# A loop over four turns written out, with constant wait values and without the steps of a ninth sequence

## The chip, the cores and the metric

One core of one Trainium2 chip runs the kernel. The metric is the device time of one execution in microseconds (us), as the median of several runs. TensorE (PE) multiplies matrices and loads its weights (PEld), VectorE (DVE) and ScalarE (ACT) work on tiles, GpSimd (POOL) and SyncE (SP) issue DMA transfers. Each engine runs its own instructions in order. They meet at semaphores: an instruction raises one when it is done, another waits until it has reached a value.

## The reference

An input of 8 sequences, each of 512 tokens by 128 features, goes through four layers. Every layer adds an attention and a feed-forward part, each on a normalised copy of x:

```
x = x + L0_attn(layernorm(x))   # rotary, linear attention
x = x + L0_ffn(layernorm(x))    # one of 8 experts for each token
x = x + L1_attn(layernorm(x))   # 16 heads, softmax
x = x + L1_ffn(layernorm(x))    # causal attention, gated ffn, 2 of 8 experts
x = x + L2_attn(layernorm(x))   # 8 heads, causal, linear
x = x + L2_ffn(layernorm(x))    # shared expert and 4 of 16
x = x + L3_attn(layernorm(x))   # 16 heads, softmax
x = x + L3_ffn(layernorm(x))    # 2 of 8 experts of width 256
```

No sequence depends on another.

## The kernel before

The eight sequences run as two streams with a set of tiles each. Stream 0 takes sequences 0 to 3 and stream 1 sequences 4 to 7, one of each in a turn; there are four turns (`TURNS`). For every engine the program of one sequence is a generator, `stream(i, when)`, that yields after each step; a step is a piece of work whose position on the five engines corresponds. `advance` writes out the next steps of a generator. `run_turn` takes a step of one stream and a step of the other in alternation, so that each engine's order is fixed, and the second stream lags 20 steps (`LAG`) behind the first. A turn starts with the first stream 20 steps ahead. It writes the rest of the first stream's sequence beside the second stream's sequence, and then, beside the last 20 steps of the second stream, the first 20 steps of the first stream's next sequence: its input load (line 465), two layernorms, the first attention and the routing of the first feed-forward part. `begin_turns` writes the first 20 steps of the very first sequence ahead of the loop.

On every engine the loop is a hardware loop, `Fori(0, TURNS)`: its body, one turn, stands in the program once, and its counter is a register. Semaphores are never reset; they count on over the turns. A sequence raises each semaphore by a fixed total, `EVENTS[name]`, so a wait inside the loop asks for

```
return (turn + self.stream) * EVENTS[name] + (count - self.stream * EVENTS[name])
```

(`Count.value`), which is computed into a register by register operations on the waiting engine. Ahead of the loop the turn is a plain number, and the waits there ask for constants. An instruction carries one wait; further waits of the same instruction stand on an instruction in front of it, a separate semaphore instruction or one of the register operations.

As the body is the same on every turn, the last turn also writes the first 20 steps of a next sequence. They load row 4 of the input into stream 0's tile and work on it; nothing of them is stored.

The last part of a sequence is `ffn("moe3")`, 16 blocks (two for each of 8 experts). For TensorE a block is the gate matmul (into bank 0), the up matmul (bank 2) and the out matmul of the block before (bank 3), each f32 of 512 columns in two passes, and in every second block, ahead of the gate, a bf16 matmul that broadcasts the expert's weights (bank 1). ScalarE takes the tanh of the gate (line 585), VectorE multiplies (line 830, which frees the gate's bank; line 839, which makes the operand of out and frees the up bank) and, in the blocks with a broadcast, weights the operand of up first (line 827). Line 836 is the wait for up and line 838 the wait for an operand buffer, both in front of line 839. Line 1110 adds the result to x, SyncE stores x (line 485), waits for the landing (line 488), and then loads the stream's next input (line 465). TensorE's first matmul of a sequence waits for that load. All matmuls are written by a helper and have line 1133, the transposes of the routing line 1192. Lines 496, 1124 and 1481 are the loops of SyncE, VectorE and TensorE. Lines 942 and 945 are two VectorE operations of the first attention; 945 has two waits in front of it (lines 943 and 944).

Of the kernel before, what the change touches and what calls it, by code (L numbers as in the profile page):

```python
# [16 lines left out]
TURNS = NB // STREAMS  # L17
# [25 lines left out]
def constant_table():  # L43
# [45 lines left out]
    x_loaded=16, mstaged=96, mstacked=96, ostaged=256, oback=16, x_stored=16, window=192, l2z=1, squared=15,  # L89
# [9 lines left out]
class Count:  # L99


    def __init__(self, sems, chain, when=None, stream=0):
        self.sems, self.chain, self.when, self.stream = sems, chain, when, stream
        self.seen, self.made, self.last = {}, {}, None

    def value(self, name, count):
        turn = self.when.turn if self.when else 0
        if isinstance(turn, int):
            return turn * EVENTS[name] + count if turn else count


        return (turn + self.stream) * EVENTS[name] + (count - self.stream * EVENTS[name])

# [22 lines left out]

class When:


    def __init__(self, turn):  # L140
        self.turn = turn
# [46 lines left out]
LAG = 20  # L188
# [20 lines left out]
def network(nc, inp, const, x_in, x_out):  # L209
    ctx = ExitStack()  # L210
    with ctx:
# [44 lines left out]
        window = sb("window", [P, 3 * 2048])  # L256
# [39 lines left out]
        for i, n in enumerate(ROWB):  # L296
# [98 lines left out]
        counts = {}  # L395
# [6 lines left out]
                           v="vf", bv=None),  # L402
# [36 lines left out]
        def _(sp_eng):  # L439
            for dst, src in first_loads:  # L440
                sp_eng.dma_start(dst, src).then_inc(shared["first_loaded"], 16)

            def stream(i, when):
                z = Z[i]
                sems = z.sems
                sp = Count(sems, None, when, i)
                counts.setdefault(("sp", i), sp)
# [16 lines left out]

                dma(z.x[:], x_in[TURNS * i + when.turn]).then_inc(*sp.tell("x_loaded", 16))
                yield from idle(STEPS_0 + NORM + BEFORE_MAXIMA)
# [17 lines left out]
                sp_eng.wait_ge(sems["resid"], sp.next("resid", 8))  # L484
                dma(x_out[TURNS * i + when.turn], z.x[:]).then_inc(*sp.tell("x_stored", 16))
# [4 lines left out]
            ahead, when = begin_turns(stream)  # L490

# [3 lines left out]
            sp_eng.wait_ge(shared["consts"], CONSTS_READY)  # L495
            with sp_eng.Fori(0, TURNS) as turn:
# [54 lines left out]
        def _(act_eng):  # L551
            act_eng.wait_ge(shared["first_loaded"], 16 * len(first_loads))
            run = act_eng.activation

            def stream(i, when):
                z = Z[i]
                sems = z.sems
                act = Count(sems, "act_step", when, i)
                counts.setdefault(("act", i), act)
# [136 lines left out]

            ahead, when = begin_turns(stream)
# [3 lines left out]
            with act_eng.Fori(0, TURNS) as turn:  # L701
                ahead, when = run_turn(stream, ahead, when, turn)


        @block.vector
        def _(v):
# [6 lines left out]

            def stream(i, when):
                z = Z[i]
                sems = z.sems
                dve = Count(sems, "dve_step", when, i)
                counts.setdefault(("dve", i), dve)
# [393 lines left out]

            ahead, when = begin_turns(stream)

# [8 lines left out]
            v.tensor_scalar(half_bu, V["L2_attn_bu"], 0.5, None, ALU.mult).then_inc(shared["consts"], 1)  # L1123
            with v.Fori(0, TURNS) as turn:
                ahead, when = run_turn(stream, ahead, when, turn)


        @block.tensor
        def _(t_eng):
# [4 lines left out]

            def stream(i, when):
                z = Z[i]
                sems = z.sems
                pe = Count(sems, None, when, i)
                counts.setdefault(("pe", i), pe)
# [336 lines left out]

            ahead, when = begin_turns(stream)

            t_eng.wait_ge(shared["w_loaded"], 16 * n_loads)
            t_eng.wait_ge(shared["consts"], CONSTS_READY)  # L1480
            with t_eng.Fori(0, TURNS) as turn:
                ahead, when = run_turn(stream, ahead, when, turn)

# [50 lines left out]
```

## Time and profile before

| what | value |
|---|---|
| time of three runs | median 4191.12 us (4179.98 to 4191.91) |
| span of the profiled execution, first to last instruction | 4187.5 us |
| mean granted TensorE clock | 0.889 |
| TensorE busy | 3611.4 us (86%), 17962 matmuls |
| VectorE busy | 2472.0 us (59%) |
| ScalarE busy | 1497.1 us (36%) |
| stretches of the four turns, to TensorE's branch | 1019.4, 1027.7, 1026.1 and 1028.7 us, from 79.6 us |

The profile is of one execution, and its own time is known by its span alone; the median of the three runs lies 3.6 us above it. All times inside the profile count from the first instruction. Busy time counts neither waits nor what an engine's sequencer does by itself: register operations, branches, separate semaphore instructions, the issue of a DMA. The sequencers' own rows are marked PEldq, DVEq, SPq and so on. Two matmuls overlap as modelled, so two passes at full clock show as 1.02 us and four as 1.88.

### The profile page before, as it was taken

How to read it: one execution, taken by the hardware profiler on the slowest of the kernel's cores; microseconds unless marked ns; L12 is line 12 of the kernel's file. 1: busy time of each engine (PE TensorE's matmuls, PEld its weight loads, DVE VectorE, ACT ScalarE, POOL GpSimd, SP SyncE). 2: the span in 40 equal slices, each digit the busy share in tenths (PEclk: the TensorE clock that was granted, in tenths of full speed). 3: DMA queues.
4: the chain of work that ended last, by engine and by line, in shares of the span. 5: the costliest groups of instructions: out<-in, count | busy, mean ns of one | idle time of the engine just before them, and what ended most of it. 6: DMA issues, size and time to landing. Idle time of an engine off the chain costs nothing.

```text
span 4187.5 us, 55674 instructions
## 1 busy us (share of the span) xinstructions
PE 3611.4 (86%) x17962; PEld 1891.5 (45%) x17962; DVE 2472.0 (59%) x4878; ACT 1497.1 (36%) x2793; POOL 72.4 (2%) x68
## 2 busy tenths in 40 slices
PE   5798998899889888889978989888988888988898
PEld 3434555334443455533444344543445345554344
DVE  4655466755565646665556465667465835566845
ACT  0275411362137531146114643124512455212541
POOL 0000000000000000000000000000000000000000
PEclk7799898899889988899978999789997999979999
DMA  3000000000000000000000000000000000000000
GB/s 99 1 8 7 2 3 14 31 2 6 29 2 7 7 1 16 1 31 2 6 29 2 7 7 1 16 1 31 2 6 29 2 11 3 1 16 1 31 1 8
DMA packets 38077, 49.67 MB, mean 12 GB/s; under 512 B 23438, under 2 KB 28314, under 8 KB 36378
## 3 DMA queue, kind: packets, MB, share of 16 engines
q0 software_dynamic: 6656, 28.31, 2.1%
q1 hardware_dynamic: 31130, 17.65, 1.6%
q8 instruction: 161, 2.64, 0.3%
q14 instruction: 130, 1.06, 0.1%
HBM read 40.97 MB, written 4.98 MB: 11 GB/s over the span
## 4 chain that ended last, share of the span: by engine, by line
PE 66%; DVE 19%; issue 8%; ACT 5%; DMA 1%; DVEq 0%; SPq 0%; ACTq 0%
PE bank L1133 66%; DVE mx L882 3%; ACT stacks L616 2%; ACT probs L628 2%; DVE mx L879 1%; DVE stat L733 1%; DVE stat L735 1%; DVE stat L737 1%; DVE osum L830 1%; DVE Vp L868 1%; ACT stacks L612 1%; DMA x<-in_L_attn_X 1%; DVE osum L834 1%; DVE xc L743 1%; DVE wsp L815 0%
## 5 line engine op out<-in xcount | busy, mean ns | idle before, releaser
L1133 PE MATMUL bank<-stacks 128*128 128x512 bf16 (+3 forms) x3072 | 817.5, 368 | 128.9 <-DVE mx L882 42.7
L628 ACT ACTIVATE probs<-bank 128x512 f32<-128x512 f32 (+3 forms) x1536 | 738.8, 551 | 251.1 <-PE bank L1133 248.8
L882 DVE TENSOR_REDUCE mx<-bank 128x2 f32<-128x1024 f32 x512 | 601.1, 1220 | 157.7 <-PE bank L1133 156.0
L1133 PEld LDWEIGHTS bank<-stacks 128*128 128x128 bf16 x3072 | 279.0, 100 | 774.5 <-ACT probs L628 368.2
L585 ACT ACTIVATE osum<-bank 128x512 f32<-128x512 f32 x296 | 176.6, 597 | 923.8 <-PE bank L1133 922.7
L1133 PE MATMUL bank<-probs,Vp 128*32 128x512 f32 (+3 forms) x3072 | 369.4, 553 | 1.5 <-ACT probs L628 1.5
L1133 PE MATMUL bank<-h,window 128*128 128x512 f32 x640 | 343.7, 623 | 3.5 <-DVE osum L830 3.5
L1133 PE MATMUL bank<-probs,stackb 128*64 128x256 bf16 (+1 forms) x2304 | 299.4, 333 | 34.6 <-DVE Vp L868 33.0
L1133 PE MATMUL bank<-osum,window 128*128 128x512 f32 x576 | 311.1, 628 | 10.1 <-DVE osum L839 10.1
L830 DVE SCALAR_TENSOR_TENSOR osum<-osum,bank 128x512 f32<-128x512 f32 x296 | 202.1, 683 | 144.9 <-ACT osum L585 143.7
L839 DVE SCALAR_TENSOR_TENSOR osum<-osum,bank 128x512 f32<-128x512 f32 x296 | 203.6, 688 | 140.7 <-PE bank L1133 123.2
L616 ACT ACTIVATE stacks<-bank,cs 128x512 bf16<-128x512 f32 x384 | 280.0, 788 | 16.5 <-PE bank L1133 11.4
L564 ACT ACTIVATE sq<-xc 128x512 f32<-128x512 f32 x75 | 47.2, 629 | 647.2 <-DVE xc L743 647.2
L879 DVE TENSOR_REDUCE mx<-bank 128x1 f32<-128x128 f32 (+3 forms) x512 | 213.6, 483 | 87.1 <-PE bank L1133 87.1
L1133 PE MATMUL bank<-cs,stat 128*128 128x128 f32 x1000 | 191.0, 354 | 69.2 <-DVE stat L737 59.0
L1133 PEld LDWEIGHTS bank<-probs,stackb 128*64 128x64 bf16 (+1 forms) x2304 | 165.8, 115 | 159.2 <-DVE Vp L868 36.2
L1133 PEld LDWEIGHTS bank<-cs,stat 128*128 128x128 f32 x1000 | 169.4, 255 | 142.9 <-DVE stat L737 123.5
L1133 PE MATMUL bank<-sq,window 128*128 128x512 f32 x384 | 217.8, 651 | 5.9 <-DVE sq L827 5.5
L612 ACT ACTIVATE stacks<-bank 128x512 bf16<-128x512 f32 x192 | 116.7, 608 | 220.2 <-PE bank L1133 219.7
L1133 PEld LDWEIGHTS bank<-cs,sq 128*128 128x128 f32 x928 | 141.6, 231 | 108.8 <-ACT sq L564 65.4
L1133 PE MATMUL bank<-cs,sq 128*128 128x1 f32 x928 | 144.5, 277 | 49.0 <-ACT sq L564 25.8
L1133 PEld LDWEIGHTS bank<-osum,window 128*128 128x128 f32 x576 | 114.8, 202 | 158.3 <-issue 138.7
(211 smaller groups left out, 4175.5 us busy)
## 6 DMA issues: line engine op xcount, KB each, us to landing
window<-in_L_ffn_w POOLq DMA_DIRECT2D x12, 1024.0 KB, 7.1
window<-in_L_ffn_ew POOLq DMA_DIRECT2D x12, 512.0 KB, 6.7
window<-in_L_ffn_w POOLq DMA_DIRECT2D x12, 256.0 KB, 4.0
stacks<-in_constants SPq DMA_DIRECT2D x1, 3072.0 KB
x<-in_L_attn_X SPq DMA_DIRECT2D x9, 256.0 KB, 2.6
out_dram<-osum SPq DMA_DIRECT2D x128, 16.0 KB
stacks<-out_dram SPq DMA_DIRECT2D x8, 256.0 KB, 2.6
window<-in_L_ffn_e_win POOLq DMA_DIRECT2D x4, 512.0 KB, 5.7
```

Of the source, the lines that this page charges most:

```text
L564: run(z.sq[:], z.xc[:], ACT.Square).then_inc(*act.tell("squared"))
L585: run(z.tanh[:, i % 2, :], B[0], ACT.Tanh, scale=0.5).then_inc(*act.tell("tanh"))
L612: run(unit_pair(z.Q), src, ACT.Copy).then_inc(*act.tell("stacked"))
L616: run(unit_pair(z.K[odd]), src, ACT.Identity, scale=C["own"][:, odd:odd + 1], bias=C["carry"][:, odd:odd + 1]).then_inc(*act.tell("stacked"))
L628: run(z.probs[:, 4 * (n % 2) + c, q], B[(4 * n + c) % 3][:, q], ACT.Exp, scale=cfg["scale"]).then_inc(*act.tell("prob"))
L733: tt(t, y, y, ALU.mult).then_inc(*dve.tell())
L735: stt(t, t, -0.5, var, ALU.mult, ALU.mult).then_inc(*dve.tell())
L830: stt(s, s, 1.0, B[0], ALU.add, ALU.mult).then_inc(*dve.tell("gate_used"))
L839: stt(z.gated[:, i % 2, :], s, 0.5, B[2], ALU.mult, ALU.mult).then_inc(*dve.tell("gated"))
L879: v.tensor_reduce(z.mx[:, qt, u:u + 1], B[n % 4][:, 0:P * (qt + 1)], AX_X, ALU.max).then_inc(*dve.tell("bank_read"))
L882: v.tensor_reduce(z.mx[:, qt - 1:qt + 1, u], z.bank[:, n % 4 - 1:n % 4 + 1, :], AX_X, ALU.max).then_inc(*dve.tell("bank_read"))
L1133: return t_eng.matmul(out, lhsT, rhs, start=start, stop=stop, **kw)
```

## The change

The hardware loops are gone. `run_turns` writes out the four turns for every engine one after another, in the same order of steps, with the turn as a plain number. Every wait value is then a constant, and no register operation is needed for it. On the last turn the second stream's last 20 steps are written alone: the steps of a next sequence of stream 0 are left out on all engines, with its input load. GpSimd's loop over the window loads is written out in the same way. The steps of the eight sequences are unchanged.

```diff
     def value(self, name, count):
-        turn = self.when.turn if self.when else 0
-        if isinstance(turn, int):
-            return turn * EVENTS[name] + count if turn else count
-
-
-        return (turn + self.stream) * EVENTS[name] + (count - self.stream * EVENTS[name])
+        return self.turn * EVENTS[name] + count if self.turn else count
...
-def begin_turns(stream):
-
-    when = When(0)
-    first = stream(0, when)
+def begin(stream):
+
+    first = stream(0, 0)
     advance(first, LAG)
-    return first, when
-
-
-def run_turn(stream, first, when, turn):
...
-    when.turn = turn
-    second = stream(1, When(turn))
-    while advance(first, 1):
-        advance(second, 1)
-    when = When(turn + 1)
-    first = stream(0, when)
-    for _ in range(LAG):
-        advance(first, 1)
-        advance(second, 1)
-    assert not advance(second)
-    return first, when
+    return first
+
+
+def run_turns(stream, first):
+
+    for turn in range(TURNS):
+        second = stream(1, turn)
+        while advance(first, 1):
+            advance(second, 1)
+        if turn + 1 < TURNS:
+            first = stream(0, turn + 1)
+            for _ in range(LAG):
+                advance(first, 1)
+                advance(second, 1)
+        else:
+            advance(second)
+        assert not advance(second)
...
-            with pool_eng.Fori(0, TURNS) as turn:
-                pool = [Count(z.sems, "pool_step", When(turn), i) for i, z in enumerate(Z)]
-                weights = counts["pool", "window"] = Count(shared, None, When(turn))
+            for turn in range(TURNS):
+                pool = [Count(z.sems, "pool_step", turn) for i, z in enumerate(Z)]
+                weights = counts["pool", "window"] = Count(shared, None, turn)
...
-            with t_eng.Fori(0, TURNS) as turn:
-                ahead, when = run_turn(stream, ahead, when, turn)
+            run_turns(stream, first)
```

The last edit stands for the same one on SyncE, ScalarE and VectorE.

## Rows read from the trace of the kernel before

**Rows 1.** Chain that ended last, on the page: shares by engine.
```profile
PE 66%; DVE 19%; issue 8%; ACT 5%; DMA 1%; DVEq 0%; SPq 0%; ACTq 0%
```

**Rows 2.** Busy time, last turn: stretch, us, each engine's busy (count), PEclk, DMA.
```profile
3152.80:4181.50 1028.70, 895.45 (x4463) 469.66 (x4463) 611.36 (x1202) 372.70 (x696) 16.81 (x14) 0.89 0.03 10
```

**Rows 3.** DMA issues, page: out<-in, count, KB each, us to landing.
```profile
x<-in_L_attn_X SPq DMA_DIRECT2D x9, 256.0 KB, 2.6
```

**Rows 4.** Chain of work, 4117 to 4125: start us, us, what.
```profile
4117.30 0.69 DVE x L1110
...
4120.20 0.02 issue
...
4120.43 2.52 DMA x<-in_L_attn_X
```

**Rows 5.** Busy time by stretch, before and in the tail.
```profile
4060.00:4117.50 57.50, 53.71 (x150) 24.28 (x148) 38.95 (x78) 10.41 (x18) 0.00 (x0) 1.00 0.00 1
...
4119.42:4122.99 3.57, 0.00 (x1) 0.00 (x0) 0.26 (x1) 0.00 (x0) 0.00 (x0) 1.00 0.30 106
4123.00:4130.00 7.00, 7.00 (x16) 3.56 (x17) 1.84 (x3) 1.23 (x2) 0.00 (x0) 0.58 0.00 0
```

**Rows 6.** TensorE by shape, tail: count, ns min/median/max, first to last start.
```profile
L1133 PE MATMUL bank<-cs,stat x40: 274/275/582, 4132.3 to 4174.8; 128*128 128x128 f32 x40
...
L1133 PE MATMUL bank<-h,window x18: 590/592/1061, 4124.0 to 4175.4; 128*128 128x512 f32 x18
```

**Rows 7.** Instructions in time, 4106 to 4124: start, us, engine, line, [idle before].
```profile
4110.27 1.88 PE L1133 MATMUL bank<-h,window 128*128 128x512 f32 x4
...
4116.49 1.02 PE L1133 MATMUL bank<-h,window 128*128 128x512 f32 x2
4116.69 0.69 DVE L827 TENSOR_TENSOR sq<-h,bank 128x512 f32<-128x512 f32 x1 [1.09 <-PE bank L1133]
...
4117.55 0.60 ACT L585 ACTIVATE osum<-bank 128x512 f32<-128x512 f32 x1 [4.77 <-PE bank L1133]
...
4118.18 0.69 DVE L830 SCALAR_TENSOR_TENSOR osum<-osum,bank 128x512 f32<-128x512 f32 x1 [0.20 <-ACT osum L585]
4118.40 1.02 PE L1133 MATMUL bank<-osum,window 128*128 128x512 f32 x2
...
4118.99 0.69 DVE L839 SCALAR_TENSOR_TENSOR osum<-osum,bank 128x512 f32<-128x512 f32 x1
```

**Rows 8.** Instructions in time at the end of the run.
```profile
4183.64 0.68 DVE L1110 TENSOR_TENSOR x<-x,bank 128x512 f32<-128x512 f32 x1
```

**Rows 9.** First turn's end: chain of work, line 1481, instructions in time.
```profile
1104.09 0.02 issue
...
1104.75 2.63 DMA x<-in_L_attn_X
...
L1481 PEldq COMPARE_BRANCH  x4: 83/3732/3775, 1099.0 to 4181.4; - x4
...
1107.42 2.07 PE L1133 MATMUL bank<-x,cs 128*128 128x512 f32 x2 [3.77 <-DMA x<-in_L_attn_X]
```

**Rows 10.** Second waits on VectorE: two lines, the chain, instructions in time.
```profile
L836 DVEq EVENT_SEMAPHORE  x296: 21/21/21, 475.7 to 4180.4; - x148
...
L838 DVEq ALU_OP  x224: 40/40/40, 492.7 to 4180.5; - x112
...
48.93 0.70 DVE stacks L942
...
49.77 0.69 DVE stacks L945
...
119.58 0.69 DVE L942 TENSOR_TENSOR stacks<-probs,bank 128x512 f32<-128x512 f32 x1 [3.87 <-PE bank L1133]
120.30 0.69 DVE L945 CUSTOM_DVE_ANT_0 stacks<-stacks,probs 128x512 f32<-128x512 f32 x1
```

**Rows 11.** Instruction queue, 1110 to 2120 us: packets, MB, share.
```profile
q8 instruction: 38, 0.62, 0.2%
```

More of the change, by code:

```diff
@@ L99, with __init__ @@
 class Count:
-    def __init__(self, sems, chain, when=None, stream=0):
-        self.sems, self.chain, self.when, self.stream = sems, chain, when, stream
+    def __init__(self, sems, chain, turn=0):
+        self.sems, self.chain, self.turn = sems, chain, turn
         self.seen, self.made, self.last = {}, {}, None
     def value(self, name, count):
-        turn = self.when.turn if self.when else 0
-        if isinstance(turn, int):
-            return turn * EVENTS[name] + count if turn else count
-        return (turn + self.stream) * EVENTS[name] + (count - self.stream * EVENTS[name])
+        return self.turn * EVENTS[name] + count if self.turn else count
     def at(self, name, count):
@@ L133, in own @@
         return self.sems[name], self.value(name, count)
-class When:
-    def __init__(self, turn):
-        self.turn = turn
 def advance(program, steps=None):
@@ L441, in _, with stream @@
                 sp_eng.dma_start(dst, src).then_inc(shared["first_loaded"], 16)
-            def stream(i, when):
+            def stream(i, turn):
                 z = Z[i]
                 sems = z.sems
-                sp = Count(sems, None, when, i)
+                sp = Count(sems, None, turn)
                 counts.setdefault(("sp", i), sp)
@@ L462, in lower_maxima @@
                     yield from idle(MAXIMA - 1 + PASS + 3)
-                dma(z.x[:], x_in[TURNS * i + when.turn]).then_inc(*sp.tell("x_loaded", 16))
+                dma(z.x[:], x_in[TURNS * i + turn]).then_inc(*sp.tell("x_loaded", 16))
                 yield from idle(STEPS_0 + NORM + BEFORE_MAXIMA)
@@ L484, in stream @@
                 sp_eng.wait_ge(sems["resid"], sp.next("resid", 8))
-                dma(x_out[TURNS * i + when.turn], z.x[:]).then_inc(*sp.tell("x_stored", 16))
+                dma(x_out[TURNS * i + turn], z.x[:]).then_inc(*sp.tell("x_stored", 16))
                 yield
@@ L488, in stream @@
                 sp_eng.sem_inc(shared["paced"], 1)
-            ahead, when = begin_turns(stream)
+            first = begin(stream)
             sp_eng.wait_ge(shared["zeroed"], ZEROED)
@@ L495, in _ @@
             sp_eng.wait_ge(shared["consts"], CONSTS_READY)
-            with sp_eng.Fori(0, TURNS) as turn:
-                ahead, when = run_turn(stream, ahead, when, turn)
+            run_turns(stream, first)
         @block.gpsimd
@@ L553, in _, with stream @@
             run = act_eng.activation
-            def stream(i, when):
+            def stream(i, turn):
                 z = Z[i]
                 sems = z.sems
-                act = Count(sems, "act_step", when, i)
+                act = Count(sems, "act_step", turn)
                 counts.setdefault(("act", i), act)
@@ L695, in stream @@
                 yield
-            ahead, when = begin_turns(stream)
+            first = begin(stream)
             act_eng.wait_ge(shared["w_loaded"], 16 * n_loads)
             act_eng.wait_ge(shared["consts"], CONSTS_READY)
-            with act_eng.Fori(0, TURNS) as turn:
-                ahead, when = run_turn(stream, ahead, when, turn)
+            run_turns(stream, first)
         @block.vector
@@ L712, in ts, with stream @@
                     v.tensor_scalar(out, a, s1, s2, op0, op1)
-            def stream(i, when):
+            def stream(i, turn):
                 z = Z[i]
                 sems = z.sems
-                dve = Count(sems, "dve_step", when, i)
+                dve = Count(sems, "dve_step", turn)
                 counts.setdefault(("dve", i), dve)
@@ L1111, in stream @@
                 yield
-            ahead, when = begin_turns(stream)
+            first = begin(stream)
             v.wait_ge(shared["w_loaded"], 16 * n_loads)
@@ L1123, in _ @@
             v.tensor_scalar(half_bu, V["L2_attn_bu"], 0.5, None, ALU.mult).then_inc(shared["consts"], 1)
-            with v.Fori(0, TURNS) as turn:
-                ahead, when = run_turn(stream, ahead, when, turn)
+            run_turns(stream, first)
         @block.tensor
@@ L1133, in mm, with stream @@
                 return t_eng.matmul(out, lhsT, rhs, start=start, stop=stop, **kw)
-            def stream(i, when):
+            def stream(i, turn):
                 z = Z[i]
                 sems = z.sems
-                pe = Count(sems, None, when, i)
+                pe = Count(sems, None, turn)
                 counts.setdefault(("pe", i), pe)
@@ L1475, in stream @@
                 yield
-            ahead, when = begin_turns(stream)
+            first = begin(stream)
             t_eng.wait_ge(shared["w_loaded"], 16 * n_loads)
             t_eng.wait_ge(shared["consts"], CONSTS_READY)
-            with t_eng.Fori(0, TURNS) as turn:
-                ahead, when = run_turn(stream, ahead, when, turn)
+            run_turns(stream, first)
         made = {}
```

## The prediction

> **What bounds the kernel now.** I read the shares of the chain of work first: TensorE holds 66% of it, and the sequencers of VectorE, SyncE and ScalarE, where register operations and separate waits run, each round to 0% [rows 1]. Next the busy time by stretch. Inside a turn TensorE is busy 895 of 1028.7 us at a mean clock of 0.89 [rows 2]; in the feed-forward stretch before the tail it is busy 53.71 of 57.5 us at clock 1.00 [rows 5]. So most of a turn is matmuls in a fixed order, and work that sits on a sequencer beside a running instruction costs nothing there.
>
> Then I looked for places where something else ends last, and found two. The first is the end of the run. The input is loaded nine times for eight sequences [rows 3]: on the last turn the loop begins a ninth sequence, whose 20 steps are interleaved with the last 20 steps of the eighth. The seventh finishes at 4117.99, its store is done at 4120.20, and only then is the ninth input loaded, at 4120.43 [rows 4]. TensorE's next instruction in order is the ninth sequence's mean, so TensorE does nothing from 4119.42 to 4122.99, and the following 7 us run at a mean granted clock of 0.58 [rows 5]. From there to 4184.3 the eighth sequence has 18 gate passes left, that is nine blocks of two passes, amid the ninth's matmuls, of which the spreading of its rstd alone is 40 [rows 6]. The last addition, line 1110, ends at 4184.32 [rows 8].
>
> The second is the loop's branch. TensorE's branch takes 3.73 us three times [rows 9]. In the chain, though, it is SyncE that counts: from the landing of a store at 1104.09 to the issue of the next load at 1104.75 [rows 9].
>
> **The change, part by part.**
>
> *The ninth sequence goes.* What remains behind 4119.26, where the two 0.43 us passes of the matmul at 4118.40 end, is nine blocks of the last feed-forward part, alone. The price of a pass is the difference of four passes and two, (1.88 - 1.02) / 2 = 0.43 us [rows 7]. A block is six passes (gate, up, out, two each): 2.58 us. Every second block has a broadcast in front of it, 4116.49 - 4116.27 by the gate behind it; I take 0.22 us, half a pass for half the work (one bf16 pass). Is a lone sequence held up by the other engines instead? From the row of one block: gate starts at 4116.49, line 830 ends at 4118.87, so gate to gate_used is 2.38 us, and line 839 ends at 4119.68, 3.19 us behind the gate [rows 7]. The next gate needs the first of these: 2.38 is under 2.58, so TensorE stays the bound. In a block with a broadcast, line 827 (0.69 us) can start only when line 839 of the block before is done, 3.19 - 2.58 - 0.22 = 0.39 us behind the gate, so the up passes start 1.1 us behind it and not 0.86: 1.1 + 4 x 0.43 = 2.82 us. The other block and the broadcast of its successor make 2.80. So 2.8 us a block.
>
> The first of the nine gates starts at 4119.26 (its gate_used came at 4118.87), the ninth 8 x 2.8 = 22.4 us later, 4141.7. Behind it come 3.19 us to the end of line 839, two passes of the last out matmul until VectorE can read them (1.06 us, as from the gate at 4116.49 to line 585 at 4117.55 [rows 7]) and line 1110, 0.68: 4146.7 with small gaps. Against 4184.3 that is **37.6 us less**. Bounds: with TensorE never waiting, 8 x 2.69, it is 38.5 less. With the clock at the lower level (1.2 GHz) all through, a pass costs 0.86, eight blocks some 43 us and the end 2 us more: 15.5 less. I take the upper level. The granted clock fell behind an idle time of 3.57 us [rows 5], and alone the sequence never leaves TensorE idle for more than a few tenths.
>
> *The three loop branches go.* At each, the store of the turn's second sequence must land before the load of the next: 1104.75 - 1104.09 = 0.66 us with the branch, 4120.43 - 4120.20 = 0.23 where the same two instructions stand inside the loop's body [rows 4, 9]. Three times 0.43 is **1.3 us less**. TensorE's 3.73 us are under this: behind the four transposes that follow the branch, its next matmul waits for that input until 1107.42, 3.77 us idle [rows 9], whether or not the transposes ran earlier. VectorE's work behind the transposes is hidden in the same way.
>
> The Trainium skill (Runtime: NRT & Kernel Launch, Instruction fetch mechanics) says that fetching ahead is purely sequential and that a taken branch outside the window stalls until the target is fetched. By it alone three stalls of 3.73 us, some 11 us, would go; the row makes it 1.3 us, since the input's load outlasts them.
>
> *Waits with constant values.* A register operation in front of a wait ran in the shadow of the instruction before. Line 942 of VectorE starts at 119.58 and takes 0.69; line 945 follows at 120.30, a gap of 0.03 us, with the register operations of its two waits in between [rows 10]. So dropping them gives nothing where an instruction has one wait. Where it has two or three, a wait now may ride on a register operation that is done early; with constants it needs an instruction of its own. The same pair before the loop, with constants, shows this: 49.77 - 48.93 = 0.84 us from start to start against 0.72, 0.12 more [rows 10]. Lines 836 and 838 are the commonest such place. One bound: the 224 register operations of line 838 at 0.08 us each with the gap behind them vanish from the path, 18 us less. The other: each of the 296 at line 836 is 0.12 us later on the path, 36 us more. Both are far off, since in that stretch TensorE is busy 93% of the time [rows 5] and line 839 waits for it. I take **0**, with -6 to +10 as what is likely.
>
> *Four times the code.* Over one turn the larger instruction queue moves 0.62 MB in 38 packets [rows 11], so the loop is already fetched anew on every turn; written out, it is fetched once per turn all the same. I cost it at nothing. It is hidden as long as a packet lands ahead of its use; without that cover, all four turns' 152 packets would add their wait to the path.
>
> Fills, weight loads, window loads and all arithmetic of the eight sequences stay, with their order. Sum: 4187.5 - 37.6 - 1.3 = 4148.6 us of span. The median of the runs shown, 4191.12, lies 3.6 us above the span of the profiled execution; with that, **4152 us**.
>
> **The rivals.**
>
> *The tail runs at the lower clock.* For it: this clock was granted in the tail, right behind the gap. Against it: the gap that came first is gone. Price 38 - 15.5 = 22 us: 4174.
>
> *The branches are worth their whole stall.* TensorE and VectorE would have to gain what now hides under the input's load: 3 x 3.73 = 11 us instead of 1.3: 4142. Against it stand the 3.77 us in which TensorE waits for that load.
>
> *Register operations were on the path after all.* Half of the bound of 18 us, at line 838 and its like: 4143. The 0% of the sequencers in the chain speaks against more.
>
> *Slower: waits that stand alone.* Each second or third wait becomes an instruction that starts only behind the one before it, 0.12 us later by the pair above. To be slower by over 0.3% (12.6 us, about what a measurement of this kernel can tell from no change), the gain of 38.9 must be eaten too: 51.5 / 0.12 = 430 of them on the path. Lines 836 and 838 together have 520, so it decides if over 80% of these count, or others elsewhere: 4204 and more. Where only half count (31 us), the result is 4183, no change. Against it: TensorE's 93%.
>
> *Fetching falls behind.* 152 packets at a third of a microsecond would take the gain away too. Nothing in a turn of straight code shows such gaps, so I give it little.
>
> **How the numbers follow.** Forecast (4140 to 4163 with its unknowns): 0.66. Lower clock: 0.09. Branches in full: 0.07. Register operations: 0.08. Waits alone or fetching, partly (4163 to 4178): 0.03; up to no change: 0.04; slower: 0.03. Faster by over 0.3%: 0.93; within: 0.04; slower: 0.03. The range takes in the branch and register cases, down to 4136, and the lower clock, up to 4174.
>
> **What would show it.** The input is loaded eight times. Behind the last line 485 but one TensorE goes on without a gap, its gates 2.8 us apart at clock 1.00, and line 1110 comes some 29 us behind the seventh's store, not 66. No branch on any queue; store to load at every turn's end 0.2 us. Between 80 and 4118 us of the run the stretches should agree to a few microseconds. I am wrong if that middle moves by more than 10 us either way: faster, and register operations had mattered; slower, and I would look at separate wait instructions in front of line 839 and on TensorE, then at gaps at regular distances in the code.

## The result: 1.45% faster, and more than half of it where it was forecast

The changed kernel takes 4126.82 us (median of 4 runs, 4125.08 to 4129.93) against 4191.51 us beside it: a ratio of 0.9855, with a 95% interval of 0.9831 to 0.9879. The forecast was 4152 us (4136 to 4174), so the direction and the largest term held and the time came out below the range. The profiled execution has a span of 4128.1 us, and took 4129.93 us by the clock of the runs.

From the page of the changed kernel, the chain's shares by engine, the input's loads and the instruction queue (these answer to [rows 1, 3, 11]):

```profile
PE 66%; DVE 23%; ACT 6%; issue 3%; DMA 1%; another core or an unknown queue 1%; SPq 0%; DVEq 0%; ACTq 0%
...
x<-in_L_attn_X SPq DMA_DIRECT2D x8, 256.0 KB, 2.6
...
q8 instruction: 140, 2.29, 0.2%
```

Eight loads for eight sequences. Written out, the program fetched less code in all (140 packets in the large instruction queue against 161 before), and the lines of VectorE at which the loop form has small gaps (last section) have none.

Busy time by stretch in the changed kernel: the feed-forward part before the tail, the place of the former gap, the tail, and the third turn (columns as in [rows 2, 5]):

```profile
4038.00:4095.50 57.50, 53.98 (x146) 24.37 (x145) 37.62 (x76) 10.41 (x18) 0.00 (x0) 0.97 0.00 0
4097.60:4101.00 3.40, 3.40 (x10) 1.39 (x8) 1.95 (x4) 0.60 (x1) 0.00 (x0) 1.00 0.06 23
4101.00:4125.00 24.00, 22.86 (x52) 8.99 (x51) 13.63 (x21) 4.78 (x8) 0.00 (x0) 1.00 0.00 0
...
2115.64:3136.26 1020.62, 884.89 (x4419) 464.92 (x4462) 611.05 (x1201) 372.67 (x696) 16.46 (x14) 0.89 0.03 10
```

TensorE doesn't pause behind the seventh sequence any more, and the clock stays at its upper level (1.00) up to the last addition. TensorE's work in the tail by shape, and the last addition of the seventh and of the eighth sequence (answering to [rows 6, 8]):

```profile
L1114 PE MATMUL bank<-h,window 128*128 128x512 f32 x18 | 9.2, 592 | 0.0
L1114 PE MATMUL bank<-wsp,selb 96*128 96x512 bf16 x4 | 1.5, 382 | 0.0
```

```profile
4095.54 0.68 DVE L1092 TENSOR_TENSOR x<-x,bank 128x512 f32<-128x512 f32 x1
...
4124.41 0.69 DVE L1092 TENSOR_TENSOR x<-x,bank 128x512 f32<-128x512 f32 x1 [1.22 <-PE bank L1114]
```

The eighteen gate passes are there without the 40 of the ninth's rstd. From the end of the seventh sequence's last addition to the end of the eighth's it is 28.88 us; before it was 66.34. Its nine gates start 2.82 us apart, and TensorE isn't idle for more than 0.41 us in it.

Where the other time went is read from the same addition in every turn, the one that ends moe2 of the first sequence (line 1093 before, 1075 after). The second and third of them before:

```profile
1764.33 0.68 DVE L1093 TENSOR_TENSOR x<-x,bank 128x512 f32<-128x512 f32 x1
...
2792.06 0.68 DVE L1093 TENSOR_TENSOR x<-x,bank 128x512 f32<-128x512 f32 x1
```

(Those after are shown in part 5 below.) In the kernel before it starts at 736.93, 1764.33, 2792.06 and 3819.13 us; after, at 736.01, 1756.58, 2777.16 and 3797.74. The three distances were 1027.4, 1027.7 and 1027.1 us and are 1020.56, 1020.59 and 1020.58. The account of the two profiled spans (59.4 us): tail 37.5; the three distances 20.5; ahead of the first of these additions 0.9; from the fourth to the tail 0.4; behind the last addition 0.1. The three distances hold the three turns' ends.

So two questions were left: whether the ninth sequence's steps are the 37.5, and what took 6.8 us out of every turn.

### The profile page after: what moved, and what is told of

Its sections match the earlier page's. It is cut to its first block, busy times and chain, and to the rows that moved or that the text cites. A ratio compares the mean times of both kernels' runs of the same rounds, so it can differ in the third digit from the quotient of the medians.

```text
span 4128.1 us, 45098 instructions
## 1 busy us (share of the span) xinstructions
PE 3554.3 (86%) x17672; PEld 1868.8 (45%) x17848; DVE 2450.2 (59%) x4807; ACT 1492.0 (36%) x2785; POOL 71.3 (2%) x68
## 4 chain that ended last, share of the span: by engine, by line
PE 66%; DVE 23%; ACT 6%; issue 3%; DMA 1%; another core or an unknown queue 1%; SPq 0%; DVEq 0%; ACTq 0%
PE bank L1114 65%; DVE mx L864 5%; ACT stacks L599 2%; ACT probs L611 2%; DVE mx L861 2%; DVE osum L821 1%; DVE stat L715 1%; DVE Vp L850 1%; DVE stat L717 1%; DVE stat L719 1%; DVE osum L812 1%; DVE xc L725 1%; DMA x<-in_L_attn_X 1%; DVE osum L816 1%
## 5 line engine op out<-in xcount | busy, mean ns | idle before, releaser
L1114 PE MATMUL bank<-stacks 128*128 128x512 bf16 (+3 forms) x2908 | 786.7, 368 | 131.4 <-DVE mx L864 43.6
L1114 PEld LDWEIGHTS bank<-cs,sq 128*128 128x128 f32 x896 | 131.2, 222 | 102.9 <-ACT sq L547 61.8
L1114 PE MATMUL bank<-cs,probs 128*128 128x128 f32 x768 | 148.0, 381 | 34.0 <-ACT probs L618 34.0
## 6 DMA issues: line engine op xcount, KB each, us to landing
window<-in_L_ffn_w POOLq DMA_DIRECT2D x12, 1024.0 KB, 7.1
```

What stands on the lines that cost most here:

```text
L1114: return t_eng.matmul(out, lhsT, rhs, start=start, stop=stop, **kw)
```

## The experiments

**1. The ninth sequence's steps alone.** In the changed kernel, the twenty steps are written behind the fourth turn again:

```
-        if turn + 1 < TURNS:
-            first = stream(0, turn + 1)
-            for _ in range(LAG):
-                advance(first, 1)
-                advance(second, 1)
-        else:
-            advance(second)
+        first = stream(0, turn + 1)
+        for _ in range(LAG):
+            advance(first, 1)
+            advance(second, 1)
```

> The changed kernel with the twenty steps of a ninth sequence written after the fourth turn again, still in constants (their results are stored nowhere, as in the kernel before). Theory (the ninth's steps were worth 37.5 us, all of it in the tail, and the other 21.8 us of the gain come from the form of the waits): 4126.8 + 37.5 = 4164 us (4160 to 4169), a ratio to the kernel before of about 0.994, and the traces differ from the changed kernel's only behind stream 0's last residual addition. Rival (the ninth's steps did nothing in the tail and the whole gain is that of the waits and the loop): 4127 us. Rival (the ninth's steps also cost something ahead of the tail): over 4169 us.

Measured: 4160.43 us, ratio 0.9931 (0.9911 to 0.9951), 33.6 us above the changed kernel's median. Its tail takes 63.09 us, 34.2 more than without the steps, and its turns' distances are 1020.58, 1020.60 and 1020.59. So the ninth's steps cost 34.2 us in the tail and nothing ahead of it. The other 3.3 of the 37.5 us lie between the two tails that have these steps, with the same 178 matmuls. Before:

```profile
4117.98:4184.32 66.34, 56.52 (x178) 29.29 (x176) 37.99 (x97) 10.37 (x18) 0.00 (x0) 0.87 0.03 9
```

Here:

```profile
4091.95:4155.04 63.09, 51.46 (x178) 27.19 (x176) 37.84 (x97) 10.26 (x18) 0.00 (x0) 0.95 0.03 9
```

The mean granted clock is 0.95 here and was 0.87 before; why it differs was not tested.

**2. The last turn alone written out.** The loops of before run over three turns, and the fourth stands behind them in constants, without the ninth:

```
-            with v.Fori(0, TURNS) as turn:
+            with v.Fori(0, TURNS - 1) as turn:
                 ahead, when = run_turn(stream, ahead, when, turn)
+            last_turn(stream, ahead, when)
```

> The kernel before with its loop over three turns only, and the fourth turn written out behind it in constants and without the ninth sequence. Theory: the tail's 37.5 us are gained, and of the 21.8 us that the waits' form was worth in four turns one turn's share, about 5.5 us: 4191.5 - 43 = 4148.5 us (4145 to 4152), and the three turns in the loop last as long as before. Rival (the gain ahead of the tail comes from the loop as such, its branches at the turns' ends or its start): 4152 to 4154 us if the branches are what counts, since two of three are left, with nothing gained inside the last turn.

Measured: 4146.34 us, ratio 0.9904 (0.9879 to 0.9928). The tail is 28.87 us here as well. As expected in the sum; but the distances of its turns are 1024.0, 1027.1 and 1026.6 us, so "5.5 us for one turn" isn't to be read from it.

**3. One engine's loop at a time.** Each engine has a loop of its own, and each can be written out alone (ninth sequence kept):

```
-            with v.Fori(0, TURNS) as turn:
+            for turn in range(TURNS):
                 ahead, when = run_turn(stream, ahead, when, turn)
```

> The kernel before, ninth sequence and all, with only VectorE's loop written out in constants; the four other engines keep their loops and register values. The same for all engines, with the ninth sequence, took 4160.4 us, so there are 28 us to share out; moving two early waits in VectorE's blocks alone gave 6.5 of them. Theory V (the rest is VectorE's too: its other pairs of waits and its 4084 register operations): 4160 to 4168 us. Theory T (the rest comes from TensorE's register operations and waits): 4177 to 4184 us.

Measured: 4165.22 us, ratio 0.9943 (0.9926 to 0.9959); before took 4190.38 beside it.

> The kernel before, ninth sequence and all, with only TensorE's loop written out in constants. Theory V: 4184 to 4191 us, as before. Theory T: 4166 to 4176 us.

Measured: 4184.62 us, ratio 0.9987 (0.9976 to 0.9997); distances 1027.4, 1027.5, 1027.4 as before.

> The kernel before with the loops of VectorE and of TensorE written out in constants, those of ScalarE, SyncE and GpSimd kept. By either theory nearly all of the 28 us, or somewhat more, since ScalarE keeps the form in which its waits met no delay: 4150 to 4163 us. If it stays above 4168 us, a third engine has a part in it.

Measured: 4165.15 us, ratio 0.9935 (0.9918 to 0.9951); distances 1020.6 three times.

> The kernel before with only ScalarE's loop written out in constants. In the changed kernel's trace ScalarE's attention exponentials (line 611) start up to 83 ns behind their last wait where before they started 23 ns behind it, 14 us in all. Theory (that is on the path, if only in part): 4190 to 4202 us. Rival (ScalarE isn't what sets the end in the attention): 4185 to 4191 us.

Measured: 4194.69 us, ratio 1.0009 (0.9999 to 1.0018): a loss, if any, of a few microseconds.

VectorE's register form is the cause, with 25 us of the 28 that all five engines' constants give (before against the run of part 1, which keeps the ninth sequence). TensorE's three branches of 3.73 us go away in the second of these runs, and in its profile the turns don't get shorter. That profile is of an execution of 4190.48 us; by the interval of the ratio TensorE's constants may gain 1 to 10 us alone, but beside VectorE's they add nothing (4165.15 against 4165.22).

**4. What it is on VectorE.** The same block of moe2 in the chain of work, before and after. Before (start us, us, what):

```profile
1811.82 0.60 DVE osum L830
1812.43 0.03 issue
1812.46 0.04 DVEq L833
1812.50 0.04 issue
1812.54 0.70 DVE osum L834
1813.24 0.03 issue
1813.27 0.04 DVEq L838
1813.31 0.04 issue
1813.35 0.06 DVE osum L839
```

After:

```profile
1803.18 0.60 DVE osum L812
1803.79 0.02 issue
1803.81 0.70 DVE osum L816
1804.51 0.02 issue
1804.53 0.69 DVE osum L821
```

Before, VectorE's queue wakes on a register operation (lines 833, 838, 0.04 us each), and the multiplication follows 0.11 us behind the result that it needs. After, it follows 0.02 us behind. The reason is the order in which the waits are written, as the semaphores in the records show. The own result's wait stands first and the block's other waits behind it. In the register form the next wait's value has to be computed first, and the waits written so far ride on that operation. In the constant form the wait written first stays on the multiplication, and the others go to one separate semaphore instruction in front (line 820 carries two of them), which in this block is done early.

With the trace's semaphore events, every start can be set against the last event that it waited for. By that, of a turn's 74 blocks 34 started 112 ns behind their own result and 24 started 181 ns behind the up matmul, and the 16 weightings of moe2 112 ns; with constants these are 24, 80 to 94 and 24 ns. What lies above 24 ns adds up to 48.6 us on VectorE before and 9.8 after. (Such sums move by one or two microseconds with the way in which starts and events are matched; the differences used here are larger.) On ScalarE it went from nothing to 14.1 us: there the attention's exponential (line 611) has its late wait written second.

Two edits test this. The first puts the waits on an instruction ahead again, in the constant form:

```
                             v.wait_ge(*dve.own())
+                            v.sem_inc(shared["paced"], 1)
                             v.wait_ge(sems["bcast"], dve.next("bcast"))
...
                         if i >= 2:
+                            v.sem_inc(shared["paced"], 1)
                             v.wait_ge(sems["used"], dve.at("used", used0 + i - 1))
```

> The changed kernel, all in constants and without the ninth, with an increment of a semaphore that nobody waits for written into each feed-forward block where the kernel before had its register operation, so that the waits for the own result and for the up matmul ride on that instruction and no longer on the multiplication. Theory (what costs is that a wait is met on an instruction ahead of the one that needs it): these multiplications start 90 to 180 ns behind the release again instead of 24 to 80, and 20 to 30 us come back: 4147 to 4157 us. Rival (constants, no branches and fewer register operations are the gain): 4125 to 4130 us.

Measured: 4155.02 us, ratio 0.9916 (0.9897 to 0.9936): 28 us back by the medians. The profiled execution is the fastest of the four (4149.44; the others 4154.88 to 4155.25), so its profile shows 20 of them. The block in its chain:

```profile
1807.17 0.60 DVE osum L812
1807.78 0.03 issue
1807.80 0.02 DVEq L815
1807.83 0.09 issue
1807.91 0.70 DVE osum L817
1808.61 0.03 issue
1808.64 0.05 DVEq L821
1808.69 0.09 issue
1808.78 0.69 DVE osum L823
```

The delays are 164 ns (own result), 121 ns (up matmul) and 136 ns (weightings), 39.4 us on VectorE in all, with no loop and no register operation. Nor is there one instruction more: the profile has 45098, as the change's, and VectorE's separate semaphore instructions are 654 in both, since the ones written take the place of those that the constants needed. The addition at the end of moe2 in turns two and three is 1027.4 us apart, as before:

```profile
1760.38 0.68 DVE L1077 TENSOR_TENSOR x<-x,bank 128x512 f32<-128x512 f32 x1
...
2787.78 0.68 DVE L1077 TENSOR_TENSOR x<-x,bank 128x512 f32<-128x512 f32 x1
```

The place of the wait is enough to cost the time.

The second mends the blocks inside the loop of before, by putting the two early waits ahead of the tanh's:

```
+                        if sel is not None and kind == "moe2":
+                            v.wait_ge(sems["bcast"], dve.next("bcast"))
+                        if i >= 2:
+                            v.wait_ge(sems["used"], dve.at("used", used0 + i - 1))
                         v.wait_ge(sems["tanh"], dve.next("tanh"))
```

> The kernel before, with its loop over turns, its register values, its branches and its ninth sequence; only in VectorE's feed-forward blocks two waits that are released long before (the wait for an earlier block's last matmul, and in moe2 the one for the broadcast) stand ahead of the wait for the tanh, so that no register operation is left between the wait for the block's own previous result and the multiplication that needs it. Theory (the waits' place is what the constants bought): the multiplication at line 839 of before starts 24 ns behind its own result instead of 112, and some 80 ns behind the up matmul instead of 181; of before's blocks 24 a turn are of the second kind and 34 of the first, and 16 of moe2's weighting go from 112 to 24, so 24 x 0.10 + 50 x 0.088 = 6.8 us a turn, 27 us in four if all of it is on the path: 4164 to 4172 us. Rival (the loop's branches, or the mere number of register operations, are what cost the time): both are still there, so 4188 to 4193 us.

Measured: 4181.97 us, ratio 0.9985 (0.9975 to 0.9995). The delays did fall to 24 and 93 ns, VectorE's sum to 21.5 us, but only 6.5 us were gained. My expectation missed by 10 to 18 us, and the rival's range, 4188 to 4193, by 6. Leaving these two waits out instead (both are implied by the tanh's) was to show whether it was the moved waits:

> The kernel before, loops, register values and ninth sequence kept; in VectorE's feed-forward blocks the two waits that the tanh's wait already implies (for an earlier block's last matmul, and in moe2 for the broadcast, both issued by TensorE ahead of the gate matmul that the tanh reads) are not written at all, where the experiment before moved them ahead. So the multiplications start 24 ns (own result) and about 90 ns (up matmul) behind the release, as there, and nothing is put in front of the tanh's multiplication (there lines 834 and 827 had 3.5 us each of new idle time). Theory 1 (those 7 us are what the moved waits cost, and the blocks' waits alone are worth about half of VectorE's 25 us): 4174 to 4180 us. Theory 2 (the two halves of VectorE's part, the blocks' waits and its other register operations, have to go together, since the streams' chains run side by side): 4181 to 4186 us. The theory with which I began (the blocks' waits are nearly all): 4162 to 4170 us.

Measured: 4185.15 us, ratio 0.9981 (0.9972 to 0.9990), with 20.7 us of delay on VectorE left. It wasn't the moved waits; the time is in the range of theory 2. Four more pairs turned round:

> The kernel before with its loops, as in the run with the implied waits left out (4185 us, 8.6 below before), and besides, four more pairs of waits on VectorE with their order turned round so that the later one rides on the computing instruction: lines 918 and 919, 969 and 971, 1053 and 1055, 1070 and 1071 of before. In before these pairs had 4.9 us of delay in all. Theory P (the rest of VectorE's 25 us are these pairs): 4168 to 4178 us. Theory R (it is the register operations themselves, their number, the gaps of 0.2 us met at fixed places of the loop form's instruction stream, and the branches): 4182 to 4188 us.

Measured: 4183.88 us, ratio 0.9984 (0.9973 to 0.9996), 16.5 us of delay left. Not the pairs either: the range of theory R is met, which named several things at once. One of them, the mere number of instructions, was tested with spare ones in the changed kernel ahead of VectorE's waits outside the blocks:

```
+                v.sem_inc(shared["paced"], 1)
                 v.wait_ge(*dve.own())
```

> The changed kernel with one more increment of a semaphore that nobody waits for, and which itself waits for nothing, ahead of VectorE's waits for its own previous result outside the feed-forward blocks, where the kernel before had a register operation: some 1,900 more instructions for VectorE's queue, no wait moved. Theory R, in the form that the mere number of instructions in the queue costs: 4133 to 4147 us. Theory P, or a cost of the branches: 4125 to 4131 us.

Measured: 4126.70 us, ratio 0.9851 (0.9833 to 0.9870). The profile has 46858 instructions against 45098, 1760 more on VectorE, and the time is the same. Number alone costs nothing here. So mending the waits inside the loop brought 6 to 9 of the 25 us that VectorE alone written out brings. What else of its register form costs time (the gaps of 0.2 us, 5.2 us in all, the register operations elsewhere) was not tested apart.

**5. Why the parts don't add up.** The distances of that one addition, turn to turn, against the delay left on VectorE, all from the profiles, each of one execution:

| kernel | VectorE's delay, us | distances, us |
|---|---|---|
| before | 48.6 | 1027.4, 1027.7, 1027.1 |
| waits apart, in constants | 39.4 | 1027.4, 1027.4, 1027.4 |
| early waits moved, loop | 21.5 | 1027.4, 1024.0, 1024.0 |
| implied waits left out, loop | 20.7 | 1027.4, 1027.5, 1027.3 |
| four more pairs, loop | 16.5 | 1024.2, 1027.5, 1027.1 |
| the change | 9.8 | 1020.6, 1020.6, 1020.6 |
| VectorE alone written out | 8.4 | 1020.6, 1020.6, 1022.8 |

Most turns lie on steps 3.4 us apart: of the 57 distances in 19 profiles, 49 are within 0.35 us of 1027.4, 1024.0, 1020.6, 1017.2 or 1013.7. Of the eight others, three are all three distances of a second profile of the change, the same program, 1022.0, 1019.2 and 1022.0 us, here the middle one:

```profile
1757.62 0.68 DVE L1075 TENSOR_TENSOR x<-x,bank 128x512 f32<-128x512 f32 x1
...
2776.83 0.68 DVE L1075 TENSOR_TENSOR x<-x,bank 128x512 f32<-128x512 f32 x1
```

The rest are two with the spare instructions (1018.6, 1019.8) and one each with VectorE alone written out, with the last turn alone written out, and with one copy (below). So the same waits don't always give the same distance, and one execution of each kernel doesn't show at which delay a step lies. To test the steps, copies that nobody reads were put ahead of each sequence's last addition in the changed kernel:

```
+                for k in range(1):          # 2 and 3 in the other two kernels
+                    v.tensor_copy(idle_tile[:, k], x[:])
                 tt(x[:], x[:], B[3], ALU.add).then_inc(*dve.tell("resid"))
```

> The changed kernel with one more copy on VectorE in front of each sequence's last residual addition (its copy is read by nobody), about 0.7 us, twice a turn. In the profiles so far the middle turns last 1027.6, 1024.0, 1020.6, 1017.1 or 1013.8 us and hardly anything between, 3.4 us apart; the changed kernel's last 1020.6. Theory S (a turn's time goes in steps, so that a small loss or gain inside it is either swallowed or paid with a whole step): the two middle turns last 1020.6 or 1024.0 us, nothing else. Rival (times add up): 1021.3 to 1022.0 us each.

> The same with two such copies, 1.4 us a sequence, 2.8 a turn. Theory S: middle turns of 1020.6 or 1024.0 us. Rival: 1022.0 to 1023.4 us.

> The same with three such copies, 2.1 us a sequence, 4.2 a turn. Theory S: middle turns of 1020.6, 1024.0 or 1027.4 us. Rival: 1022.7 to 1024.8 us.

Measured: 4128.46, 4140.64 and 4139.03 us (ratios 0.9844, 0.9876 and 0.9870). The copies write 16-bit numbers and put the addition off by 0.34 us each, not 0.7, so the doses are 0.7, 1.3 and 2.0 us a turn. The addition at the end of moe2 in turns two and three, in the changed kernel:

```profile
1756.58 0.68 DVE L1075 TENSOR_TENSOR x<-x,bank 128x512 f32<-128x512 f32 x1
...
2777.16 0.68 DVE L1075 TENSOR_TENSOR x<-x,bank 128x512 f32<-128x512 f32 x1
```

with one copy:

```profile
1756.83 0.68 DVE L1076 TENSOR_TENSOR x<-x,bank 128x512 f32<-128x512 f32 x1
...
2777.42 0.68 DVE L1076 TENSOR_TENSOR x<-x,bank 128x512 f32<-128x512 f32 x1
```

with two:

```profile
1756.13 0.68 DVE L1076 TENSOR_TENSOR x<-x,bank 128x512 f32<-128x512 f32 x1
...
2780.12 0.68 DVE L1076 TENSOR_TENSOR x<-x,bank 128x512 f32<-128x512 f32 x1
```

One copy: 1020.59, as without (its first distance is 1021.90, off the steps). Two: 1024.0; three: 1024.0 as well, in every turn. By these distances it is a staircase, and the times beside each other say so too: the second copy costs 12.2 us and the third nothing, where each adds 2.7 us in four turns. (By the ends of the turns it is less clean: 1024.6 and 1023.4 with two copies, since the copies stand just there.) With one copy the second turn's end comes 3.2 us later than without, and an addition of the next turn's layer 0 that ends at 2220.7 still 3.6 us; when both sequences have layer 1 behind them, 0.3 us of it is left. Between them lie these stretches in the changed kernel, with one copy and with two (columns as above):

```profile
2311.50:2318.40 6.90, 5.55 (x42) 3.70 (x41) 3.71 (x6) 0.80 (x2) 0.00 (x0) 1.00 0.03 7
2318.40:2325.20 6.80, 5.49 (x27) 5.40 (x27) 1.89 (x3) 2.18 (x4) 0.00 (x0) 0.50 0.02 5
2325.20:2331.60 6.40, 4.83 (x29) 2.20 (x30) 1.42 (x3) 3.54 (x7) 0.00 (x0) 1.00 0.15 18
```

```profile
2318.40:2325.20 6.80, 5.49 (x28) 5.40 (x28) 1.22 (x2) 2.18 (x4) 0.00 (x0) 0.52 0.03 7
```

```profile
2318.40:2325.20 6.80, 5.45 (x40) 3.60 (x39) 3.70 (x6) 0.80 (x2) 0.00 (x0) 0.97 0.03 7
2325.20:2331.60 6.40, 5.09 (x24) 5.00 (x25) 1.24 (x2) 2.19 (x4) 0.00 (x0) 0.50 0.02 5
```

With one copy the lower level (1.2 GHz, 0.50) falls on the same microseconds as without, though the addition that ends at 2220.7 had come 3.6 us later; with two it comes later. That the clock's changes hold the turns to these steps fits these rows; no run here changed the clock alone, so it is argued and not shown. How long the lower level lasts doesn't decide it: in the ten distances of 1024.0 us it lasts between 208 and 232 us. Nor were the change's 6.8 us a turn won there: it lasts 225, 219 and 222 us of the three distances before, and 222 us of each after.

**6. A better version.** In the changed kernel, the wait that is released last was written first where that wasn't so (ScalarE's exponential, line 927, VectorE's multiplication in the blocks where the up matmul is the later one, TensorE's up matmul):

```
-                        if n >= 2:
-                            act_eng.wait_ge(sems["pv"], act.at("pv", n0 + n - 1))
                         for c in range(4):
                             act_eng.wait_ge(sems["sc2"], act.next("sc2"))
+                            if n >= 2 and c == 0:
+                                act_eng.wait_ge(sems["pv"], act.at("pv", n0 + n - 1))
```

> The changed kernel with the order of some pairs of waits turned round, so that the one that is released last is written first and rides on the instruction itself: ScalarE's attention exponential (score matmul first, 14 us of delay in the changed kernel), line 927 (own result first, 0.9 us), the up matmul's wait first in those of VectorE's blocks where it comes last (34 a turn at 56 ns, 7.6 us), TensorE's up matmul (the weighted input first, 2.2 us). Theory: each of these starts 24 ns (TensorE 43) behind its release, and 4 to 14 us of the 25 go from the end: 4113 to 4123 us. Rival (these are not on the chain that sets the end): 4125 to 4130 us.

> The kernel of the turned pairs, and besides the two implied waits of the feed-forward blocks left out. VectorE's separate semaphore instructions become fewer by some 170, but these were released early and done beside other work: 0 to 3 us less than with the turned pairs alone, 4112 to 4123 us. Rival (each separate semaphore instruction costs its time in the queue): 8 us less or more.

> The changed kernel unchanged, beside the others: 4125 to 4130 us.

Measured beside each other: 4112.32 us (4109.30 to 4127.10; ratio 0.9819, 0.9801 to 0.9837), 4113.42 us (ratio 0.9816, 0.9797 to 0.9834), and the change itself 4128.25 us (ratio 0.9841, 0.9828 to 0.9855). The two new versions are alike, some 15 us below the change by the medians; the first is 0.7 us below its expected range. The intervals of the ratios still overlap, and two of five executions of the first (4122.64, 4127.10) and one of the second (4129.38) lie where the change does. In the profile of the first, under 3 us of VectorE's delay are left and none of ScalarE's, and the distances are one and two steps lower, 1017.2, 1013.7 and 1017.2:

```profile
1752.99 0.68 DVE L1083 TENSOR_TENSOR x<-x,bank 128x512 f32<-128x512 f32 x1
...
2766.72 0.68 DVE L1083 TENSOR_TENSOR x<-x,bank 128x512 f32<-128x512 f32 x1
```

Here the clock has a part: its lower level lasts 208, 198 and 208 us of these distances, where it lasted 222 in the change.

## Why the prediction was right and wrong

**The ninth sequence: right.** 37.6 us were worked out, 37.5 measured. The blocks alone, 2.8 us each (2.82 measured), TensorE as their bound, and the clock at its upper level with TensorE idle for 0.41 us at most: all stands in the rows above. The rival of a lower clock didn't come. That the two figures agree to 0.1 us is in part luck: the steps themselves cost 34.2, and the tail of before, from which the forecast subtracts, was 3.3 us longer than the same steps with constants.

**The branches: right, but a term of its own it isn't.** From the second sequence's last addition to the second addition of the next sequence, the distance went from 30.94, 30.88 and 31.50 us to 30.52, 30.51 and 30.55: 1.7 us in three, where 1.3 was forecast. From the store's landing to the issue of the load it went from 0.66, 0.60 and 0.61 us to 0.08 each, not to 0.23, since the register operations that were left in the 0.23 are gone too:

```profile
1097.11 0.02 issue
...
1097.19 2.65 DMA x<-in_L_attn_X
```
 
The rival of 11 us falls with these distances. The Trainium skill (Runtime: NRT & Kernel Launch, Instruction fetch mechanics) says that a taken branch outside the window stalls until its target is fetched. The trace agrees in that TensorE's taken branches last 3.73 us and the last one, which isn't taken, 0.08 [rows 9]; what the time goes to no row shows. Here the stall lay beside a wait that lasts as long.

**Fetching: right.** Nothing shows for four times the code, and less of it was fetched in all (140 packets against 161).

**Waits with constant values: the step that failed.** It was put at 0, with -6 to +10 as likely. What the tail (37.5) and the turn ends (1.7) leave of the 59.4 us is some 20 us less, and that is all of the miss (4128.1 us of span against 4148.6). The sign came from one pair, lines 942 and 945 [rows 10]. That pair is the exception: its own result's wait is written second, so constants move it to the separate instruction, and it does lose, 0.9 us in all. In the blocks it is written first. Beside it [rows 10] stood the other case: the trace has line 838 as a register operation that itself carries the wait for the own result, so it can't have run in the shadow of that result's instruction. The rival "register operations were on the path after all" had the mechanism, and was priced too low: half of 224 x 0.08 us. It left out the blocks that the up matmul releases (181 to 80 ns) and the weightings of moe2. TensorE's 93% in one stretch was held against it, and that stretch isn't the turn. The 0% of VectorE's queue in the chain [rows 1] was held against it as well; but a chain counts 0.04 us for a register operation and puts the rest of the delay under "issue", which had 8% (not all of it is lost time: in the run with the waits apart it is 3%, and the time is lost all the same).

**The size of that step.** That the bound of -18 us comes near the result is luck: it counts 224 places at 0.08 us and nothing else, while some 39 us of delay went on VectorE, 14 came on ScalarE, and in the profile each turn gave back two steps of 3.4 us. A forecast from rows of before couldn't have had the steps, since all of its turns are on one.

**What I said would show it wrong** did: the middle of the run moved by more than 10 us, and register operations had mattered.

What stays open: why the loop with its waits mended (16.5 us of delay left) kept most of its turns at 1027 us, whether by the steps or by what else VectorE's register form costs; why one program is on the steps in one execution and off them in another; and whether the clock makes them.

## What to carry to other kernels

Ask of every instruction with several waits which one is released last, and see to it that this one rides on the instruction itself: with constants, write it first; with register values, keep a value that has to be computed from standing behind it. Before a small saving is priced as so many places by so many nanoseconds, compare the same instruction's distance from turn to turn in several profiles: where the turns sit on steps, a saving below a step may be worth nothing, and the next one the whole step. Take these profiles from more than one execution of the same kernel, since two of one program can differ by 1.4 us a turn.

## What the runs showed of the hardware that I had not expected

- A wait met on a register operation or on a separate semaphore instruction starts VectorE's next instruction 80 to 181 ns behind the release; on the instruction itself, 24 ns. The Trainium skill (Perfetto Trace Analysis, Identifying Dependency Chains) says that semaphore instructions with additional waits may be put ahead of an instruction that waits on several engines. The trace agrees (232 of them at line 820), and the turned pairs show what it matters which wait goes there.
- 1,760 spare semaphore instructions on VectorE, waiting for nothing, cost no time.
- In the loop form VectorE's queue showed gaps of about 0.2 us at fixed places of a turn's instructions (in the first turn numbers 192, 1471, 1600, 1856, 2112 and 2368 of its queue, and again one turn on), seen at lines 735 and 737 as 24 gaps, 5.2 us. Written out, these lines have none. What makes them is not known.
- A turn's time goes mostly in steps of 3.4 us (49 of 57 distances): 0.7 us of added copies a turn is swallowed in the middle turns, 1.3 and 2.0 cost 3.4 alike. A second profile of the change, which lies between the steps, shows that it isn't a rule.
